# A two-layer graph network on one core: six of eight self terms take x in transposed form from memory instead of through TensorE

**Trace summary.** One profiled execution on the slowest core, in us unless ns is written; L12 is line 12 of the kernel. 1 busy time (PEld: TensorE's weight loads), 2 busy tenths in 40 slices (PEclk: granted clock), 3 DMA queues, 4 the chain that ended last, 5 costly groups with the idle time before them and its releaser, 6 DMA issues.

```text
span 2170.8 us, 29209 instructions
## 1 busy us (share of the span) xinstructions
PE 2163.0 (100%) x9814; PEld 1796.9 (83%) x9814; DVE 1660.1 (76%) x1741; ACT 1418.2 (65%) x1557; POOL 16.3 (1%) x36
## 2 busy tenths in 40 slices
PE   9999999999999999999999999999999999999999
PEld 7888888888888888888888888888888888888888
DVE  8998978786775765866888686777786777777798
ACT  7988776675665654755776565566675666656576
POOL 0000000000000000000000000000000000000000
PEclk9999999999999999999999999999999999999999
DMA  9999888787776765776878686777787778778795
GB/s 374 383 352 336 313 312 283 249 307 257 266 247 224 240 228 195 259 246 215 319 273 296 235 294 239 270 263 270 251 298 254 270 244 299 269 284 309 272 365 205
DMA packets 165257, 600.42 MB, mean 277 GB/s; under 512 B 18352, under 2 KB 18736, under 8 KB 165168
## 3 DMA queue, kind: packets, MB, share of 16 engines
q1 hardware_dynamic: 160992, 584.06, 75.4%
q0 software_dynamic: 4176, 15.21, 2.0%
HBM read 590.81 MB, written 8.39 MB: 276 GB/s over the span
## 4 chain that ended last, share of the span: by engine, by line
PE 98%; DMA 1%; ACT 0%; DVE 0%; issue 0%; SPq 0%; DVEq 0%
PE lead_acc L955 54%; PE side_acc L955 28%; PE work_ps L955 14%; PE work_ps L876 2%; DMA a_ring<-in_adj_t 1%; PE side_acc L876 1%; PE work_ps L869 0%; PE lead_acc L971 0%; DVE a_rest L701 0%; ACT a_high L499 0%; ACT h_all L458 0%; DVE o_buf L858 0%; SPq L407 0%; DVE stats L644 0%; ACT g_high L516 0%
## 5 line engine op out<-in xcount | busy, mean ns | idle before, releaser
L701 DVE TENSOR_TENSOR a_rest<-a_ring,a_high 128x1024 fp32r<-128x1024 f32 x1104 | 1325.4, 1221 | 487.6 <-ACT a_high L499 475.4
L499 ACT ACTIVATE a_high<-a_ring 128x1024 fp32r<-128x1024 f32 x1103 | 1158.0, 1057 | 714.5 <-PE side_acc L955 595.2
L955 PE MATMUL lead_acc<-a_high,g_high 128*128 128x512 f32 x1738 | 538.9, 391 | 0.6 <-ACT a_high L499 0.3
L955 PE MATMUL lead_acc<-a_rest,g_high 128*128 128x512 f32 x1738 | 536.2, 390 | 0.4 <-DVE a_rest L701 0.2
L955 PE MATMUL lead_acc<-a_high,g_rest 128*128 128x512 f32 x1738 | 535.4, 389 | 0.0
L955 PEld LDWEIGHTS lead_acc<-a_rest,g_high 128*128 128x128 f32 x1738 | 325.6, 188 | 71.1 <-DVE a_rest L701 3.8
L955 PEld LDWEIGHTS lead_acc<-a_high,g_rest 128*128 128x128 f32 x1738 | 326.1, 188 | 68.5 <-DVE g_rest L705 0.5
L955 PEld LDWEIGHTS lead_acc<-a_high,g_high 128*128 128x128 f32 x1738 | 323.9, 188 | 66.7 <-ACT a_high L499 1.6
L955 PE MATMUL side_acc<-a_high,g_rest 128*128 128x512 f32 x896 | 276.2, 389 | 0.0
L955 PE MATMUL side_acc<-a_rest,g_high 128*128 128x512 f32 x896 | 276.2, 389 | 0.0
L955 PE MATMUL side_acc<-a_high,g_high 128*128 128x512 f32 x896 | 276.0, 389 | 0.0
(11 more groups left out here) (62 smaller groups left out, 463.7 us busy)
## 6 DMA issues: line engine op xcount, KB each, us to landing
a_ring<-in_adj_t SPq DMA_DIRECT2D x1104, 512.0 KB, 4.8
x_rows<-x_buf POOLq DMA_DIRECT2D x8, 512.0 KB, 5.1
h_all<-in_adj_t POOLq DMA_DIRECT2D x8, 512.0 KB, 6.8
part<-in_x_rows SPq DMA_DIRECT2D x7, 512.0 KB, 7.9
out_rows<-o_buf POOLq DMA_DIRECT2D x7, 512.0 KB, 5.2
h_all<-x_rows POOLq DMA_DIRECT2D x6, 512.0 KB, 5.8
part<-in_x_rows SPq DMA_DIRECT2D x2, 256.0 KB, 3.2
consts_sb<-in_consts SPq DMA_DIRECT2D x1, 384.0 KB, 9.0
```

The lines of the kernel that those rows point to most:

```text
L499: nc.scalar.activation(a_high[:, u % DEPTH], slab_of(blk, u), ACT.Copy).then_inc(high_ready, 1)
L701: nc.vector.tensor_tensor(a_rest[:, u % DEPTH], slab_of(blk, u), a_high[:, u % DEPTH].bitcast(F32), ALU.subtract).then_inc(rest_ready, 1)
L955: mm = nc.tensor.matmul(acc[:, cols(half)], w[:, g, u], a[:, u % DEPTH, cols(half)], start=opens and u == 0 and (w, a) == (g_high, a_high) ...
```

**Starting point.**

| quantity | before |
| --- | --- |
| time, median of 3 | 2171.59 us |
| profiled execution: its own time / its span | 2172.85 us / 2170.8 us |
| PE busy / weight loads (overlapping) | 2163.0 us (100%) / 1796.9 us (83%) |
| VectorE (DVE) busy | 1660.1 us (76%) |
| ScalarE (ACT) busy | 1418.2 us (65%) |
| DMA over the span | 600.42 MB, mean 277 GB/s |
| granted TensorE clock | 1.00 in all eleven stretches of the span that were read |

**Reference program.**

```python
# x: 8192 x 128, adj: 8192 x 8192, all float32; W = [W_self | W_neigh], 128 x 256
h = maximum(layernorm(x), 0)
x = x + h @ W_self.T + (adj @ h) @ W_neigh.T + b        # layer 0: the "self term" is h @ W_self.T
h = maximum(layernorm(x), 0)
g = relu((adj @ h) @ W1 + b1)                           # layer 1, two sweeps over adj
g = relu((adj @ g) @ W2 + b2)
return x + g
```

**Modification.** Chunks 0 and 1 are transposed as before. For chunks 2 to 7, x comes a second time, already transposed by the host (`x_turned`, features on partitions). The per-row scale and shift of the normalisation (`x_norm`) are written to memory and read back broadcast to all 128 partitions into `o_buf`; VectorE multiplies and adds them (`scale_turned`, `shift_turned`), ScalarE applies the ReLU in place, and TensorE multiplies the result by `W_self` into `work_ps`. This happens inside chunk c for chunk c's own self term, at slab 11 (slab 26 for chunk 2), instead of in chunk 0. `base_plus_x` of these chunks reads the product from PSUM, so `save_turned` and `save_self` go for them.

```diff
--- before.py
+++ after.py
@@ -152,6 +152,9 @@
 WARM_UP = 11
 
 
+TURNED = 2
+
+
 STATS = {5: (1, range(0, 4)), 6: (1, range(4, SLABS)),
          17: (2, range(0, 2)), 18: (2, range(2, 4)), 21: (2, range(4, 6)), 22: (2, range(6, SLABS)),
          **{23 + s: (3, range(s, s + 1)) for s in range(SLABS)}}
...
@@ -327,6 +342,12 @@
         def x1_place(c):
             i = chunks[c][1]
             return h_all[:, 0, chunk_cols(i + 2)] if i < FETCHED else x_buf[:, i % 2]
+
+        def norm_place(k):
+
+            if 2 <= k <= CHUNKS:
+                return x_norm[:, k - 1, 0], x_norm[:, k - 1, 1]
+            return inv, shift
 
         def last_block(c):
             return SLABS * (starts[c + 1] - starts[c] - 1)
@@ -423,9 +444,27 @@
             pool.wait_ge(identity_set, 1)
             nc.gpsimd.affine_select(out=identity[:], in_=identity[:], compare_op=ALU.not_equal, fill=1.0,
                                     base=0, pattern=[[-1, P]], channel_multiplier=1).then_inc(identity_set, 1)
+            def store_norm(i):
+                pool.wait_ge(shift_ready, ln_unit(i) + 1)
+                pool.dma_start(norm_dram[i].rearrange("q p s -> p q s"), x_norm[:, i]).then_inc(norm_stored[i], 16)
+
+            def load_turned(i):
+
+                pool.wait_ge(self_product, i)
+                pool.wait_ge(norm_stored[i], 16)
+                pool.dma_start(norm_rows_sb[:], norm_dram[i].rearrange("q p s -> q (p s)").unsqueeze(0).to_broadcast(
+                    [P, 2, R])).then_inc(turned_loaded, 16)
+                pool.dma_start(turned_x[:], x_turned[i]).then_inc(turned_loaded, 16)
+
+            store_norm(TURNED)
+            load_turned(TURNED)
+            for i in range(TURNED + 1, CHUNKS):
+                store_norm(i)
             for i in range(CHUNKS):
                 pool.wait_ge(applied_saved, i + 1)
                 pool.dma_start(x1_dram[i], x_buf[:, i % 2]).then_inc(x1_stored[i % 2], 16)
+                if TURNED < i + 2 < CHUNKS:
+                    load_turned(i + 2)
             for p in range(2):
                 pool.wait_ge(x1_stored[p], 16 * (CHUNKS // 2))
             for j in reversed(range(1, CHUNKS)):
...
@@ -473,6 +513,10 @@
                 if i >= 2:
                     act.wait_ge(self_product, i - 1)
                 nc.scalar.activation(o_buf[:, i % 2], work_ps[:], ACT.Copy).then_inc(turned_saved, 1)
+
+            def relu_turned(i):
+                act.wait_ge(turned_shifted, i - TURNED + 1)
+                nc.scalar.activation(turned_x[:], turned_x[:], ACT.Relu).then_inc(turned_ready, 1)
 
             def save_self(i):
                 act.wait_ge(self_product, i + 1)
@@ -555,12 +599,10 @@
                             deviation(ln_unit(b + 1), range(SLABS))
                         if u in NORM_AT:
                             norm_x(ln_unit(b + 1), b + 1, range(NORM_AT[u], NORM_AT[u] + 1))
-                    if u == SAVE_TURNED_AT.get(b, 7):
+                    if u == SAVE_TURNED_AT.get(b, 7) and b < TURNED:
                         save_turned(b)
-                    if u == (14 if b < CHUNKS - 1 else 5) and b:
+                    if u == 14 and 1 <= b <= TURNED:
                         save_self(b - 1)
-                    if u == 12 and b == CHUNKS - 1:
-                        save_self(b)
                     if slab == SLABS * lead_ends[0] + 3:
                         save_sum(0)
                 elif c < CHUNKS:
@@ -571,13 +613,17 @@
                             deviation(ln1_unit(0), range(SLABS))
                         if 4 <= slab <= 11:
                             norm_x1(0, range(slab - 4, slab - 3))
-                        if slab == 21:
+                        if slab == 22:
                             deviation(ln1_unit(1), range(SLABS))
-                        if 22 <= slab <= 23:
-                            norm_x1(1, HALF_CHUNK[slab - 22])
+                        if slab == 23:
+                            relu_turned(2)
+                        if 24 <= slab <= 31:
+                            norm_x1(1, range(slab - 24, slab - 23))
                     else:
                         if slab == 5:
                             save_side(c - 1)
+                        if slab == 7:
+                            relu_turned(c)
                         if slab == 13:
                             deviation(ln1_unit(c - 1), range(SLABS))
                         if 14 <= slab <= 15:
...
@@ -675,9 +722,29 @@
                 slab_stats(ln_unit(i), x_raw[:, chunk_cols(i)], slabs)
 
             def base_plus_x(i):
-                dve.wait_ge(self_saved, i + 1)
-                nc.vector.tensor_tensor(base[:, chunk_cols(i)], base[:, chunk_cols(i)], x_raw[:, chunk_cols(i)], ALU.add
+                if i < TURNED:
+                    dve.wait_ge(self_saved, i + 1)
+                else:
+                    dve.wait_ge(self_product, i + 1)
+                product = base[:, chunk_cols(i)] if i < TURNED else work_ps[:]
+                nc.vector.tensor_tensor(base[:, chunk_cols(i)], product, x_raw[:, chunk_cols(i)], ALU.add
                                         ).then_inc(base_has_x, 1)
+
+            def by_row(columns):
+                return columns.rearrange("f (s p) -> f s p", p=P)
+
+            def norm_by_row(q):
+                return norm_rows_sb[:, q].rearrange("f (p s) -> f s p", s=SLABS)
+
+            def scale_turned(i):
+                dve.wait_ge(turned_loaded, 32 * (i - TURNED + 1))
+                nc.vector.tensor_tensor(by_row(turned_x[:]), by_row(turned_x[:]), norm_by_row(0), ALU.mult
+                                        ).then_inc(turned_scaled, 1)
+
+            def shift_turned(i):
+                dve.wait_ge(turned_scaled, i - TURNED + 1)
+                nc.vector.tensor_tensor(by_row(turned_x[:]), by_row(turned_x[:]), norm_by_row(1), ALU.add
+                                        ).then_inc(turned_shifted, 1)
 
             def add_base_bias(i):
                 dve.wait_ge(base_has_x, i + 1)
...
@@ -774,10 +842,10 @@
                             x_stats(b + 2, range(STATS_AT[u], STATS_AT[u] + 1))
                             if u == 10:
                                 variance(ln_unit(b + 2), range(SLABS))
-                        if u == 13 and b in (3, 5):
-                            base_plus_x((b - 3) // 2)
-                        if u == 13 and b in (4, 6):
-                            add_base_bias((b - 4) // 2)
+                        if u == 5 and b == CHUNKS - 2:
+                            base_plus_x(0)
+                        if u == 11 and b == CHUNKS - 2:
+                            add_base_bias(0)
                     at = slab - SLABS * lead_ends[0]
                     if at == 5:
                         first_output(0)
@@ -789,20 +857,32 @@
                     if c == 2:
                         if slab == 2:
                             row_shift(ln1_unit(0), range(SLABS))
+                        if slab == 16:
+                            base_plus_x(1)
                         if slab == 17:
+                            add_base_bias(1)
+                        if slab == 18:
                             first_output(1)
-                        if slab == 18:
+                        if slab == 19:
                             x1_stats(1, HALF_CHUNK[0])
-                        if slab == 19:
+                        if slab == 20:
                             x1_stats(1, HALF_CHUNK[1])
                             variance(ln1_unit(1), range(SLABS))
                         if slab == 21:
+                            scale_turned(2)
+                        if slab == 22:
+                            shift_turned(2)
+                        if slab == 23:
                             row_shift(ln1_unit(1), range(SLABS))
-                        if slab == 22:
+                        if slab == 42:
                             base_plus_x(2)
-                        if slab == 23:
+                        if slab == 43:
                             add_base_bias(2)
                     else:
+                        if slab == 4:
+                            scale_turned(c)
+                        if slab == 5:
+                            shift_turned(c)
                         if slab == 9:
                             first_output(c - 1)
                         if slab == 10:
@@ -885,13 +965,22 @@
                     pe.wait_ge(self_saved, i)
                 by_weights(side_acc, o_buf[:, i % 2], w_self).then_inc(self_product, 1)
 
+            def self_term_in_chunk(i):
+
+                pe.wait_ge(applied_saved, i)
+                pe.wait_ge(turned_ready, i - TURNED + 1)
+                by_weights(work_ps, turned_x, w_self).then_inc(self_product, 1)
+
             def apply_weights(c):
                 pe.wait_ge(sum_ready, c + 1)
                 if c:
                     pe.wait_ge(applied_saved, c)
                 else:
```

(30 more changed lines are left out.)

**Outcome.** New time over old: 1.0018, so close to no change.

The changed kernel takes 2175.45 us (median of 22 runs, 2174.60 to 2177.22) against 2171.65 us before (22 runs, 2171.17 to 2172.27): 3.80 us slower. The ratio is 1.0018, with a 95% interval of 1.0012 to 1.0024. The profiled execution took 2175.47 us with a span of 2173.7 us.

What follows compares the result with a forecast made beforehand. TensorE was taken to bound the kernel: 2171.6 - 5.2 (transposes) + 2.5 (about 2 in chunk 0, 0.5 in chunk 2) = 2168.9 us. The forecast was 2168.7 us, 8 times in 10 between 2165.8 and 2175.0 us.

Steps and rivals of the forecast that it cites:

- Six transposes leave TensorE's path, 5.2 us: On TensorE's path in chunk 0, removing six transposes of 0.87 us each was to save 5.2 us.
- The self products only move, at the same price: Six self products, 10.7 us in all, leave chunk 0 and come back in chunks 2 to 7.
- In chunks 3 to 7 the two additions fit in the ring's lead: In chunks 3 to 7, VectorE's two additions were to fit in the lead, with no loss in the sum.
- Chunk 0 gives back about 2 us in waits for tiles and VectorE: Chunk 0 must run 15.9 us shorter; about 2 us of that was expected back as waits.
- VectorE as a second limit of chunk 0: In chunk 0, VectorE was to want about 22.1 us per pair of blocks against 21.8 us available.
- Chunk 2 pays 0.5 us because VectorE is crowded there: In chunk 2, VectorE gets scaling, shifting and chunk 1's base work; about 0.5 us given back.
- the way to the slow side: Chunk 0, bound by DMA and VectorE, gains only 5 of 15.9 us; about 2177 us; slower given 0.15.

**Why the prediction was wrong.**

The prediction was 2168.7 us (its own sum gives 2168.9 us), 2.9 us faster than before, with a range up to 2175.0 us; the kernel took 2175.45 us and became 3.8 us slower. The main cause is that the two additions which scale and shift a transposed chunk read their factors with a stride of eight elements and take 2.13 us each instead of 1.22 us; where they stand, VectorE falls behind and TensorE waits 0.83 us in each of five chunks. With the factors read at unit stride and nothing else changed, the kernel took 2171.36 us, 4.1 us less than the changed kernel's 2175.45 us. (Read so, each row gets the factors of another row; the instructions and their sizes are the same.) Two smaller losses come on top, 3.5 us in chunk 0, of which the prediction had 2 us, and 1.05 us at the end of the program, and together the three outweigh the 5.2 us that the transposes gave.

- **Six transposes leave TensorE's path, 5.2 us: right.** With both hindrances out of the way (unit stride, and the load of chunk 2's transposed x and factors taken out of chunk 0) the kernel took 2167.85 us, 3.7 us below the kernel before. That is 5.2 us less about 0.3 us still lost in chunk 0, 0.2 us on the self products and 0.7 us of longer ending (3.45 us against 2.75 us after VectorE's last instruction): -4.0 us by the sum.
- **The self products only move, at the same price: right.** Each of chunks 2 to 7 became 1.82 us longer with unit stride, against 1.79 us that a self product took in chunk 0.
- **"In chunks 3 to 7 the two additions fit in the ring's lead": this is the step that failed.** The ring's lead is, here, the work that VectorE has finished ahead of TensorE. The prediction gave the pair no price of its own and put its cost at nothing; the only addition that it priced, one of the same size at unit stride, takes 1.22 us. Measured, each of the two took 2.13 us, and TensorE waited 0.83 us in each of the five chunks, 4.15 us in all. The diff showed the view that reads the factors in `o_buf` with its slab index innermost in memory and its row index outermost, a step of 32 bytes from element to element, and a price for that was in no row. At 2.44 us for the pair the step would have been right: nothing waits in these chunks with unit stride. At 4.26 us the wait is 0.83 us, so VectorE's lead at that place covers, as an estimate, 4.26 - 0.83 = 3.4 us of added work. The Trainium skill has the rule, in "Advanced Engine Details and Errata", section "Memory Cachelines": SBUF is read in lines of 16 bytes, and reads that land in a different line each time are slower. The traces agree in direction, 2.13 us against 1.22 us; the page gives no price.
- **Chunk 0 gives back about 2 us in waits for tiles and VectorE: the place was right, the size was not.** It gave back 3.5 us: from the second self product to the first output product it took 122.48 us, where the kernel before without its transposes and self products would take 118.94 us. The prediction named the load of chunk 2 (1.5 MB) as some 4 us of transfer and let at least half of it vanish into slack. There is little slack: without transposes and self products the tiles alone ask for 385 GB/s and DMA showed 411 GB/s at most. Loaded at 67 us, as in the changed kernel, the data held tiles back (one took 10.92 us); loaded at 170 us, near the end of chunk 0, it made the first output product wait 1.63 us; loaded in chunk 2, it left 0.3 us of loss, 3.2 us less than in the changed kernel (119.25 us against 122.48 us for the stretch).
- **VectorE as a second limit of chunk 0: close, but priced too high.** The prediction had it want 22.1 us per pair of blocks where TensorE takes 21.8 us. In the run with the load outside chunk 0 VectorE made no pause from 80 to 183 us and needed 21.9 us per pair, and chunk 0 lost only 0.3 us. Why it needs less was not tested. In the trace of the kernel before, an addition that starts at 137.49 us is followed by the next at 138.61 us, 1.12 us later, though it is recorded with 1.21 us, so busy times that are added up can come out too long.
- **Chunk 2 pays 0.5 us because VectorE is crowded there: wrong, it paid nothing** beyond its self product (1.82 us).
- **The ending was not in the sum.** After VectorE's last instruction the program runs 1.05 us longer in the profile than before the change, more than a quarter of the net loss. Twelve unused semaphores in the kernel before did not lengthen it; six stores and six loads added on GpSimd's queue gave 0.2 us in the profile. What lengthens it stays open.

So the way to the slow side that the prediction named, chunk 0 gaining only 5 of 15.9 us, was not what happened: chunk 0 gained 12.4 us, and the largest loss came from chunks that were taken to be safe.

**What to carry to other kernels.**

Price an added instruction by a row with the same access pattern, not by one of the same size: a view that puts the wrong index innermost cost 0.9 us per 1024 columns here, and with an estimated 3.4 us of lead it was the part beyond the lead that counted, once per chunk. Work taken from TensorE in a stretch raises the demand on the tiles there, here from 366 GB/s to 406 GB/s, and a load added to that stretch cost 3.2 us; in a stretch where each tile serves two products the same load cost nothing that the chunk times show. A cost that repeats with the same size in every chunk is quickly found by differencing one milestone per chunk between the two traces.

**What the runs showed of the hardware.**

VectorE's addition of 128 x 1024 float32 took 2.13 us with one operand in SBUF read at a step of 32 bytes and 1.22 us with all operands at unit stride, with that view as the only edit. In the five kernels with the change DMA moved 381 to 411 GB/s in stretches of 15 to 25 us between 50 and 186 us, with one core running. For loads issued from GpSimd the Trainium skill, "DMA: Bandwidth & Descriptors", section "Measured", lists 425 GB/s for 16 MB; none of these stretches, whose tiles are issued from SyncE, reached it. In the run with the load outside chunk 0, VectorE was busy 73.8 of the 74 us from 88 to 162 us and TensorE did not idle, so an engine without a pause is not by itself a late one.

One way to give each row its own factors at unit stride is to store them with rows innermost, in pieces of 4 bytes; this was not tried, so no kernel here shows the gain with the right self terms.
